# Second layer's loop of a two-layer kernel: product ahead of an older sum, later steps for the heads, another walk on GpSimd, the halving on two engines

## The chip, the cores and the metric

The kernel runs on one core of one Trainium2 chip. The metric is the device time of one execution in microseconds (us), the median of several runs. A profiled execution gives the trace from which the rows below are read; its span runs from the first to the last instruction.

## The reference

Two layers, each `x = x + s * silu(ffn(norm(x)))` with `s` an attention-like branch, on 32 x 256 = 8192 tokens of 128 numbers. The change touches the second layer. There attention is inside a token, between its 16 heads of 8 numbers:

```python
qkv = jnp.einsum('bnm,fm->bnf', x, Wqkv).reshape(b, n, 16, 24)   # x: normed
q, k, v = (qkv[..., :8], qkv[..., 8:16], qkv[..., 16:])
scores = jnp.einsum('bnhd,bngd->bnhg', q, k) / 8.0
attn = jax.nn.softmax(scores, axis=-1)
out = jnp.einsum('bnhg,bngd->bnhd', attn, v).reshape(b, n, -1)
s = jnp.einsum('bni,mi->bnm', out, Wproj) + bproj
# g: 8 experts of three 128x128 layers, weighted by the two best gates
x = x + s * silu(g)
```

## The kernel before, in words

All engines run programs written by hand, in order, joined by semaphores (`b_...` in layer 2). Layer 1 (attention, then experts with gathers) ends at about 480 us; a joint stage of norms and gates follows; layer 2 starts at about 564 us. It works on 16 blocks (`NB`) of 512 tokens, 4 tiles `t` of 128 tokens each; `layer1(i, p)` is one block's body on each engine, blocks 0, 1 and the last two peeled from a loop.

For each tile TensorE (PE) computes q, k and v (`qkv1`, L1332) into PSUM. ScalarE (ACT) copies k and v to SBUF (`copy_kv`, L690 to L693; v is transposed for tiles 0 to 2, so that GpSimd reads it in the order in which it writes). VectorE (DVE) multiplies every head's q with every head's k (`product`, L1038), sums over the 8 numbers (`scores`, L1042), and takes off the maxima (L1046, L1051). ScalarE exponentiates (L681, L677). GpSimd (POOL) multiplies the 256 weights with v: 2048 products for each token (`weigh_v`). For tiles 0 to 2 it walks head, number, other head (L490), its result and v laid out in this order; VectorE sums that over the other head (`sum_av`, L1073). For tile 3 (`NSUM`) it walks other head, head, number (L485): the weight is then repeated over the innermost 8 products; PE sums this one with 16 identity matmuls (`sum_heads`, L1353).

VectorE scales the heads by the softmax sums (`heads_out`, L1082, and for tile 3 `heads_out3`, L1065), PE transposes (`heads_T`, L1191), ScalarE copies (`copy_oT`, L701), PE projects (`project`, L1196 with `wproj_sb`) into bank 0. VectorE halves that and adds half the bias (`half_sp`, L1089); GpSimd multiplies by the gated experts (`add_x`, L510), waits for itself, and adds x (L513). These steps work on blocks one or two behind the tile loop.

The experts are PE matmuls (`hidden1`, L1306, `out1`, L1196), ScalarE ReLUs (L650) and weighting (`weigh_expert`, L657), and GpSimd additions of 512 numbers (`add_expert`, L498). ScalarE writes into two buffers `ysc`, so GpSimd's additions hold ScalarE back once they are two experts late, and ScalarE holds PE.

Of the kernel before, what the change touches and what calls it, by code (L numbers as in the profile page):

```python
# [8 lines left out]
P = 128  # L9
TB = 4  # L10
# [3 lines left out]
H, HD = 16, 8  # L14
# [56 lines left out]
def two_layers(nc, x, w4, wo, w1b, w2, wqkv, wproj, gate, l1, l2, l3, cols, rows, b2, b3, consts, out):  # L71
# [19 lines left out]
    with ctx:  # L91
# [110 lines left out]
        ks, vs1 = (lay(part(TB * P), "p (j c) -> p j c", j=TB) for _ in range(2))  # L202
# [117 lines left out]
        b_sb = signal("b_sb", 1, 1)  # L320
# [112 lines left out]
        def _(pool):  # L433
# [3 lines left out]
            pool.sem_inc(b_sb.sem, 1)  # L437
# [39 lines left out]
            def weigh_v(i, p, t, first):  # L477

                pool.wait_ge(b_a.sem, b_a.at(i, t + 1))
                if t == NSUM:  # L480
                    if not first:
                        pool.wait_ge(b_avp.sem, b_avp.at(i, 0))
                    a_b = A3.rearrange("p (h g) -> p g h", h=H).unsqueeze(3).to_broadcast([P, H, H, HD])
                    v_b = vs1[:, t, :].rearrange("p (g d) -> p g d", g=H).unsqueeze(2).to_broadcast([P, H, H, HD])
                    nc.gpsimd.tensor_tensor(av3.rearrange("p (g h d) -> p g h d", g=H, h=H), a_b, v_b, ALU.mult).then_inc(b_av.sem, 1)  # L485
                else:
                    a = av_of(p, t)
                    a_b = a[:, :, HD, :].unsqueeze(2).to_broadcast([P, H, HD, H])
                    v_b = vs1[:, t, :].rearrange("p (d g) -> p d g", g=H).unsqueeze(1).to_broadcast([P, H, HD, H])
                    nc.gpsimd.tensor_tensor(a[:, :, 0:HD, :], a_b, v_b, ALU.mult).then_inc(b_av.sem, 1)  # L490
# [15 lines left out]
            def add_x(i):  # L506

                pool.wait_ge(b_gy.sem, b_gy.at(i, 1))
                pool.wait_ge(b_sb.sem, b_sb.at(i, 1))
                nc.gpsimd.tensor_tensor(fin, sp1, gy, ALU.mult).then_inc(b_fin.sem, 1)  # L510
                pool.wait_ge(b_fin.sem, b_fin.at(i, 1))
                pool.wait_ge(out_done, i * 16 + 16)
                nc.gpsimd.tensor_tensor(obuf[:, :, :], byt(fin), x_all[:, tiles(i), :], ALU.add).then_inc(b_out.sem, 1)  # L513
# [28 lines left out]
        def _(act):  # L542
# [103 lines left out]

            def relu_hidden(i, n, e, edge=False):
                k = hid(n, e, edge)
                act.wait_ge(b_h.sem, b_h.at(i, k))
                av_((h1s, h2s)[n - 1][e % 2][:, :], banks[4 + k % 2][:, :], ACT.Relu,  # L650
                    bias=col((C_LB1, C_LB2)[n - 1] + e)).then_inc(b_hs.sem, 1)
# [31 lines left out]
            def copy_kv(i, t, first):  # L683
                act.wait_ge(b_qkvp.sem, b_qkvp.at(i, t + 1))
                if not first:
                    act.wait_ge(b_av.sem, b_av.at(i, t + 1 - TB))
                qkv = banks[1 + t % 2][:, 0:3 * P].rearrange("p (h c) -> p h c", h=H)
                v_h = qkv[:, :, 2 * HD:3 * HD]
                if t == NSUM:
                    av_(vs1[:, t, :].rearrange("p (h d) -> p h d", h=H), v_h, ACT.Copy)  # L690
                else:
                    av_(vs1[:, t, :].rearrange("p (d h) -> p d h", h=H), v_h.rearrange("p h d -> p d h"), ACT.Copy)
                av_(ks[:, t, :].rearrange("p (h d) -> p h d", h=H), qkv[:, :, HD:2 * HD], ACT.Copy).then_inc(b_kv.sem, 1)  # L693
# [31 lines left out]
            def layer1(i, p, first=False, last=False):  # L725
                copy_kv(i, 1, first)
                expert_step(i, p, 0, first)
                hidden_step(i, 1)
                copy_wT(i)
                weigh_expert(i, p, 0)  # L730
                exps(i, p, 0, first)
                start_y(i, p, first)
                copy_kv(i, 2, first)
                expert_step(i, p, 2)
                if not first:
                    tanh1(i - 1, 1 - p)
                exps(i, p, 1, first)
# [5 lines left out]
                if not first:  # L743
                    copy_oT(i - 1)
                if not last:
                    copy_kv(i + 1, 0, False)
                expert_step(i, p, 6)
                exps(i, p, 3, first)
                expert_step(i, p, 7, last=last)
# [12 lines left out]
            layer1(0, 0, first=True)  # L762
            with act.Fori(0, (NB - 2) // 2) as r:
                layer1(r * 2 + 1, 1)
                layer1(r * 2 + 2, 0)
            layer1(NB - 1, 1, last=True)
            weigh_expert(NB - 1, 1, E - 1)
            tanh1(NB - 1, 1)
            copy_oT(NB - 1)

        @block.vector
        def _(dve):
# [260 lines left out]
            def product(i, t):  # L1033

                dve.wait_ge(b_kv.sem, b_kv.at(i, t + 1))
                q_b = banks[1 + t % 2][:, 0:3 * P].rearrange("p (h c) -> p h c", h=H)[:, :, 0:HD].unsqueeze(2).to_broadcast([P, H, H, HD])
                k_b = ks[:, t, :].rearrange("p (g d) -> p g d", g=H).unsqueeze(1).to_broadcast([P, H, H, HD])
                v.tensor_tensor(prod.rearrange("p (h g d) -> p h g d", h=H, g=H), q_b, k_b, ALU.mult).then_inc(b_qk.sem, 1)  # L1038
# [29 lines left out]
            def sum_av(i, p, t, first=False):  # L1068

                dve.wait_ge(b_av.sem, b_av.at(i, t + 1))  # L1070
                if t == 0 and not first:
                    dve.wait_ge(b_of.sem, b_of.at(i, 0))
# [11 lines left out]

            def half_sp(i):

                dve.wait_ge(b_s.sem, b_s.at(i, 1))
                dve.wait_ge(b_fin.sem, b_fin.at(i, 0))
                v.scalar_tensor_tensor(byt(sp1), byt(banks[0][:, :]), 0.5, hbp.unsqueeze(1).to_broadcast([P, TB, P]),  # L1089
                                       ALU.mult, ALU.add).then_inc(b_sb.sem, 1)  # L1090
# [34 lines left out]
            def layer1(i, p, before=2):  # L1125

                if before:
                    sum_av(i - 1, 1 - p, 2)
                product(i, 0)
                if before > 1:  # L1130
                    half_sp(i - 2)
# [18 lines left out]

                if before:
                    heads_out3(i - 1)
                sum_av(i, p, 0, not before)
                product(i, 2)
                scores(i, 2)
                maxima(i, 2)
                less_maxima(i, 2)

                sum_av(i, p, 1, not before)
                product(i, 3)  # L1160
# [15 lines left out]
            half_sp(NB - 2)  # L1176
# [5 lines left out]
            half_sp(NB - 1)  # L1182

        @block.tensor
        def _(pe):
# [161 lines left out]
            def sum_heads(i, before):  # L1347

                pe.wait_ge(b_av.sem, b_av.at(i, TB))
                if before > 1:  # L1350
                    pe.wait_ge(b_sb.sem, b_sb.at(i - 1, 1))
# [24 lines left out]
            def layer1(i, p, loads, before=2, last=False):  # L1376
# [88 lines left out]
```

## Time and profile before

| what | us |
|---|---|
| median of 3 runs (1087.85 to 1091.28) | 1089.55 |
| the profiled execution's own time | 1090.98 |
| its span | 1089.2 |
| busy in the span: PE, DVE, ACT, POOL | 961.6, 874.5, 646.3, 656.8 |

The time is what counts; the span leaves out 1.8 us around the instructions. Busy shares over the whole span mix the two layers, so layer 2 is to be read by itself.

### The profile page before, as it was taken

How to read it: one execution, taken by the hardware profiler on the slowest of the kernel's cores; microseconds unless marked ns; L12 is line 12 of the kernel's file. 1: busy time of each engine (PE TensorE's matmuls, PEld its weight loads, DVE VectorE, ACT ScalarE, POOL GpSimd, SP SyncE). 2: the span in 40 equal slices, each digit the busy share in tenths (PEclk: the TensorE clock that was granted, in tenths of full speed). 3: DMA queues.
4: the chain of work that ended last, by engine and by line, in shares of the span. 5: the costliest groups of instructions: out<-in, count | busy, mean ns of one | idle time of the engine just before them, and what ended most of it. 6: DMA issues, size and time to landing. Idle time of an engine off the chain costs nothing.

```text
span 1089.2 us, 20566 instructions
## 1 busy us (share of the span) xinstructions
PE 961.6 (88%) x5740; PEld 731.4 (67%) x5741; DVE 874.5 (80%) x1417; ACT 646.3 (59%) x1725; POOL 656.8 (60%) x399
## 2 busy tenths in 40 slices
PE   0669999799999999972978999999999999999993
PEld 0345555499999999972955666666666666656663
DVE  6858988656666666648579999999999999999992
ACT  1346777444343443433847777778777877777781
POOL 0164555112222222220009899999999999999996
PEclk9879999899999999995569999999999999999997
DMA  9960000001111111116000000000000000000000
GB/s 258 225 185 25 27 27 29 15 24 38 36 36 32 36 34 32 33 31 161 1 2 11 11 21 4 17 20 20 20 20 20 11 9 20 20 20 20 10 11 20
DMA packets 61249, 43.29 MB, mean 40 GB/s; under 512 B 7176, under 2 KB 54674, under 8 KB 61216
## 3 DMA queue, kind: packets, MB, share of 16 engines
q1 hardware_dynamic: 56864, 34.45, 12.8%
q0 software_dynamic: 4352, 8.43, 2.4%
q8 instruction: 17, 0.28, 0.1%
q14 instruction: 16, 0.13, 0.0%
HBM read 21.03 MB, written 17.90 MB: 36 GB/s over the span
## 4 chain that ended last, share of the span: by engine, by line
PE 51%; DVE 32%; issue 7%; POOL 3%; ACT 2%; DMA 2%; SPq 1%; DVEq 0%; POOLq 0%; ACTq 0%
PE bank L1266 12%; PE bank L1277 12%; PE bank L1196 7%; PE bank L1306 7%; DVE work L1042 7%; DVE work L1038 7%; PE bank L1353 5%; DVE work L1073 4%; PE bank L1220 1%; PE bank L1221 1%; DVE bank L1046 1%; DVE work L905 1%; DVE work L903 1%; DVE st_all L784 1%; DVE work L897 1%
## 5 line engine op out<-in xcount | busy, mean ns | idle before, releaser
L490 POOL TENSOR_TENSOR work<-work 128x2048 f32<-128x2048 f32 x48 | 218.1, 4545 | 87.7 <-ACT work L681 87.7
L1306 PE MATMUL bank<-work,l_sb 128*128 128x512 f32 x512 | 246.9, 604 | 15.7 <-ACT work L650 15.1
L474 POOL DMA_INDIRECT gs<-work x72 | 70.1, 973 | 202.2 <-DVE work L963 182.7
L1196 PEld LDWEIGHTS bank<-l_sb,wts 128*128 128x128 f32 x1024 | 133.4, 193 | 60.0 <-issue 43.3
L657 ACT ACTIVATE work<-bank,work 128x128 f32<-128x128 f32 x512 | 147.7, 383 | 31.2 <-POOL work L498 16.7
L498 POOL TENSOR_TENSOR work<-work 128x512 f32<-128x512 f32 x128 | 163.2, 1275 | 3.3 <-ACT work L657 0.6
L1306 PEld LDWEIGHTS bank<-work,l_sb 128*128 128x128 f32 x512 | 88.5, 190 | 103.3 <-issue 48.0
L1042 DVE TENSOR_REDUCE work<-work 128x256 f32<-128x2048 f32 x64 | 145.6, 2275 | 1.2
L1038 DVE TENSOR_TENSOR work<-bank,work 128x2048 f32<-128x2048 f32 x64 | 146.0, 2282 | 0.0
L1266 PE MATMUL bank<-work 128*128 128x128 f32 x1152 | 142.7, 278 | 0.0
L1196 PE MATMUL bank<-l_sb,wts 128*128 128x128 f32 x1024 | 137.2, 277 | 4.0 <-ACT work L657 4.0
L1277 PE MATMUL bank<-wts,work 128*128 x1152 | 140.2, 275 | 0.0
L1266 PEld LDWEIGHTS bank<-work 128*128 128x128 f32 x1152 | 136.9, 195 | 0.0
L1277 PEld LDWEIGHTS bank<-wts,work 128*128 128x128 f32 x1152 | 134.2, 192 | 0.0
L1073 DVE TENSOR_REDUCE work<-work 128x144 f32<-128x2304 f32 x48 | 122.4, 2549 | 4.1 <-POOL work L490 2.9
L609 ACT ACTIVATE work<-bank 128x128 f32<-128x128 f32 x72 | 20.0, 278 | 155.0 <-PE bank L1258 155.0
L650 ACT ACTIVATE work<-bank,cols_sb 128x512 f32<-128x512 f32 x128 | 89.8, 702 | 12.3 <-PE bank L1306 12.0
L650 ACT ACTIVATE wts<-bank,cols_sb 128x512 f32<-128x512 f32 x128 | 90.1, 704 | 5.8 <-PE bank L1306 5.8
L450 POOL DMA_INDIRECT xs<-work x56 | 56.9, 1016 | 53.5 <-DVE work L890 40.1
L953 DVE COPY work<-wts 128x1032 f32 x72 | 50.6, 703 | 47.1 <-issue 46.2
L969 DVE TENSOR_SCALAR work<-bank,work 128x128 f32<-128x128 f32 x288 | 80.8, 344 | 7.0 <-PE bank L1266 4.8
L1191 PE MATMUL bank<-ident,work 128*128 128x128 f32 x256 | 46.0, 320 | 42.9 <-ACT work L644 28.3
(173 smaller groups left out, 1531.8 us busy)
## 6 DMA issues: line engine op xcount, KB each, us to landing
xs<-work SPq DMA_DIRECT2D x8, 580.5 KB, 12.0
work<-xs SPq DMA_DIRECT2D x72, 64.5 KB, 1.8
x_all<-in_x SPq DMA_DIRECT2D x8, 512.0 KB, 7.2
wts<-gs SPq DMA_DIRECT2D x8, 512.0 KB, 7.2
work<-s_all SPq DMA_DIRECT2D x16, 256.0 KB, 2.4
out<-wts SPq DMA_DIRECT2D x16, 256.0 KB, 2.3
wts<-in_w1b SPq DMA_DIRECT2D x1, 2322.0 KB, 17.6
l_sb<-in_l SPq DMA_DIRECT2D x3, 512.0 KB
```

Source lines behind the costliest of these rows:

```text
L490: nc.gpsimd.tensor_tensor(a[:, :, 0:HD, :], a_b, v_b, ALU.mult).then_inc(b_av.sem, 1)
L498: nc.gpsimd.tensor_tensor(y[p], y[p], ysc[e % 2], ALU.add).then_inc(b_ya.sem, 1)
L650: av_((h1s, h2s)[n - 1][e % 2][:, :], banks[4 + k % 2][:, :], ACT.Relu, bias=col((C_LB1, C_LB2)[n - 1] + e)).then_inc(b_hs.sem, 1)
L657: r = av_(ysc[e % 2][:, j * P:(j + 1) * P], banks[6][:, j * P:(j + 1) * P], ACT.Copy, scale=cw[:, tile_of(i, j), e])
L969: r = v.tensor_scalar(hs[b][:, FC + c, :], banks[3 + 2 * b][:, c * P:(c + 1) * P], wc[b][:, 1, FF + c:FF + c + 1], 0.0, ALU.add, ALU.max)
L1038: v.tensor_tensor(prod.rearrange("p (h g d) -> p h g d", h=H, g=H), q_b, k_b, ALU.mult).then_inc(b_qk.sem, 1)
L1042: own_at["scores"] = own.add(v.tensor_reduce(S[t % 2], prod.rearrange("p (s d) -> p s d", d=HD), X, ALU.add))
L1073: v.tensor_reduce(red[:, t], av_of(p, t), X, ALU.add).then_inc(b_avr.sem, 1)
L1196: last = mm(dst[:, j * P:(j + 1) * P], src[:, j * P:(j + 1) * P], rhs, start=True, stop=True)
L1266: last = mm(banks[2 + 2 * b + e][:, c * P:(c + 1) * P], wc[b][:, e, c * P:(c + 1) * P], xsT[b], start=True, stop=True)
L1277: last = mm(banks[6 + b][:, 0:P], hs[b][:, n, :], w2x[:, bass.ds(cl + e, 1), c, :], start=(n == 0), stop=(n == 2 * FC - 1))
L1306: mm(banks[4 + k % 2][:, :], l_sb[n - 1][:, e, :], xT[p] if n == 1 else h1s[e % 2], start=True, stop=True).then_inc(b_h.sem, 1)
```

## The change

VectorE issues a tile's product before the sum of an older tile, and scales the last tile's heads after the third tile's scores. PE transposes the heads after the next block's first qkv, and projects after the last expert. ScalarE copies k and v together, untransposed, into one buffer. GpSimd's walk for tiles 0 to 2 becomes head, other head, number: the weight is repeated over the innermost 8 products, v is read 8 numbers in a row, and each product is written 16 numbers (64 bytes) after the last, since the layout of the result stays. The halving leaves VectorE: ScalarE copies bank 0 with a factor of 0.5 (`copy_sp`), GpSimd adds half the bias in an instruction of its own.

```diff
-        ks, vs1 = (lay(part(TB * P), "p (j c) -> p j c", j=TB) for _ in range(2))
+        kvs = lay(part(TB * 2 * P), "p (j h c) -> p j h c", j=TB, h=H)
...
                     a = av_of(p, t)
-                    a_b = a[:, :, HD, :].unsqueeze(2).to_broadcast([P, H, HD, H])
-                    v_b = vs1[:, t, :].rearrange("p (d g) -> p d g", g=H).unsqueeze(1).to_broadcast([P, H, HD, H])
-                    nc.gpsimd.tensor_tensor(a[:, :, 0:HD, :], a_b, v_b, ALU.mult).then_inc(b_av.sem, 1)
+                    a_b = a[:, :, HD, :].unsqueeze(3).to_broadcast([P, H, H, HD])
+                    v_b = kvs[:, t, :, HD:2 * HD].unsqueeze(1).to_broadcast([P, H, H, HD])
+                    nc.gpsimd.tensor_tensor(a[:, :, 0:HD, :].rearrange("p h d g -> p h g d"), a_b, v_b, ALU.mult).then_inc(b_av.sem, 1)
...
             def add_x(i):
 
+                pool.wait_ge(b_sp.sem, b_sp.at(i, 1))
+                nc.gpsimd.tensor_tensor(byt(sp1), byt(sp1), hbp.unsqueeze(1).to_broadcast([P, TB, P]), ALU.add).then_inc(b_sb.sem, 1)
...
+            def copy_sp(i):
+
+                act.wait_ge(b_s.sem, b_s.at(i, 1))
+                act.wait_ge(b_fin.sem, b_fin.at(i, 0))
+                av_(sp1, banks[0][:, :], ACT.Copy, scale=0.5).then_inc(b_sp.sem, 1)
...
+                av_(kvs[:, t], banks[1 + t % 2][:, 0:3 * P].rearrange("p (h c) -> p h c", h=H)[:, :, HD:3 * HD], ACT.Copy).then_inc(b_kv.sem, 1)
...
                 expert_step(i, p, 0, first)
+                if before > 1:
+                    copy_sp(i - 2)
                 hidden_step(i, 1)
...
-            def half_sp(i):
-
-                dve.wait_ge(b_s.sem, b_s.at(i, 1))
-                dve.wait_ge(b_fin.sem, b_fin.at(i, 0))
-                v.scalar_tensor_tensor(byt(sp1), byt(banks[0][:, :]), 0.5, hbp.unsqueeze(1).to_broadcast([P, TB, P]),
-                                       ALU.mult, ALU.add).then_inc(b_sb.sem, 1)
...
                 if before > 1:
-                    pe.wait_ge(b_sb.sem, b_sb.at(i - 1, 1))
+                    pe.wait_ge(b_sp.sem, b_sp.at(i - 1, 1))
...
-                if before:
-                    heads_T(i - 1)
                 expert_step(i, p, 5)
                 if not last:
                     qkv1(i + 1, 1 - p, 0, loads=loads + p)
+                if before:
+                    heads_T(i - 1)
                 expert_step(i, p, 6)
+                expert_step(i, p, 7, last=last)
                 if before:
                     project(i - 1)
-                expert_step(i, p, 7, last=last)
```

On GpSimd, in the middle of the loop's first block (weighting of tile 1, an expert's sum, then `add_x`), there stood before:

```order
L490 TENSOR_TENSOR work<-work 128x16x128
L496 REGISTER_ALU
L498 TENSOR_TENSOR work<-work 128x512
L510 TENSOR_TENSOR wts<-wts,work 128x512
L512 ISA
L513 ISA
L513 TENSOR_TENSOR wts<-wts,x_all 128x512
```

and now:

```order
L491 TENSOR_TENSOR work<-work 128x16x16x8
L497 REGISTER_ALU
L499 TENSOR_TENSOR work<-work 128x512
L510 TENSOR_TENSOR wts<-wts,work 128x512
L513 TENSOR_TENSOR wts<-wts,work 128x512
L515 ISA
L516 ISA
L516 TENSOR_TENSOR wts<-wts,x_all 128x512
```

The weighting writes in four dimensions where it wrote in three; L510 of now is the added bias, L513 the multiplication that was L510, L516 the addition of x. No register instruction stands between the added bias and the multiplication.

On VectorE, at the loop's head (sum of the block before, product and halving of this one, denominators, scores), there stood before:

```order
L1073 TENSOR_REDUCE work<-work 128x144
L1035 ISA
L1038 TENSOR_TENSOR work<-bank,work 128x2048
L1089 SCALAR_TENSOR_TENSOR wts<-bank,work 128x512
L1054 REGISTER_ALU
L1055 TENSOR_REDUCE work<-work 128x16
L1042 TENSOR_REDUCE work<-work 128x256
```

and now:

```order
L1048 TENSOR_TENSOR work<-bank,work 128x2048
L1080 ISA
L1083 TENSOR_REDUCE work<-work 128x144
L1064 REGISTER_ALU
L1065 TENSOR_REDUCE work<-work 128x16
L1052 TENSOR_REDUCE work<-work 128x256
```

The product goes first, and the halving is gone from VectorE.

## Rows read from the trace of the kernel before

**Rows 1.** Page, part 4: shares of the chain that ended last, by engine.
```profile
PE 51%; DVE 32%; issue 7%; POOL 3%; ACT 2%; DMA 2%; SPq 1%; DVEq 0%; POOLq 0%; ACTq 0%
```

**Rows 2.** Windows of two blocks: length, then busy us of each engine.
```profile
622.47:653.92 31.45, 30.61 (x162) 20.62 (x160) 30.55 (x26) 24.09 (x65) 29.27 (x14) 1.00 0.06 18
906.00:937.70 31.70, 30.86 (x162) 20.56 (x160) 30.71 (x26) 24.05 (x65) 31.27 (x16) 1.00 0.05 17
```

**Rows 3.** Waits of GpSimd from 632.1 to 1079: total us, times, longest.
```profile
POOL wts L513 <- POOL wts L510: 3.4, 12, 0.3
POOL work L490 <- ACT work L681: 1.2, 1, 1.2
```

**Rows 4.** Waits of all engines from 700 to 1000, one row.
```profile
ACT work L657 <- POOL work L498: 12.5, 14, 1.4
```

**Rows 5.** Groups on GpSimd from 632 on, shapes apart: busy us, mean ns.
```profile
L490 POOL TENSOR_TENSOR work<-work 128x2048 f32<-128x2048 f32 x42 | 190.9, 4545 | 1.2 <-ACT work L681 1.2
L498 POOL TENSOR_TENSOR work<-work 128x512 f32<-128x512 f32 x112 | 142.8, 1275 | 2.2
L485 POOL TENSOR_TENSOR wts<-work 128x2048 f32<-128x2048 f32 x14 | 57.2, 4083 | 0.0
L510 POOL TENSOR_TENSOR wts<-wts,work 128x512 f32<-128x512 f32 x16 | 20.5, 1284 | 1.7 <-DVE wts L1089 1.7
```

**Rows 6.** Timeline of GpSimd: start, duration, [idle before].
```profile
632.05 4.55 POOL L490 TENSOR_TENSOR work<-work 128x2048 f32<-128x2048 f32 x1 [1.20 <-ACT work L681]
...
655.97 4.08 POOL L485 TENSOR_TENSOR wts<-work 128x2048 f32<-128x2048 f32 x1
660.02 1.26 POOL L498 TENSOR_TENSOR work<-work 128x512 f32<-128x512 f32 x1
...
676.51 1.27 POOL L510 TENSOR_TENSOR wts<-wts,work 128x512 f32<-128x512 f32 x1
678.05 1.28 POOL L513 TENSOR_TENSOR wts<-wts,x_all 128x512 f32<-128x512 f32 x1 [0.28 <-POOL wts L510]
...
1024.58 1.26 POOL L510 TENSOR_TENSOR wts<-wts,work 128x512 f32<-128x512 f32 x1
1025.92 1.26 POOL L513 TENSOR_TENSOR wts<-wts,x_all 128x512 f32<-128x512 f32 x1
```

**Rows 7.** Timeline of VectorE, block 2: halving, denominators, heads_out3, third scores.
```profile
627.13 0.68 DVE L1089 SCALAR_TENSOR_TENSOR wts<-bank,work 128x512 f32<-128x512 f32 x1
627.73 0.41 DVE L1055 TENSOR_REDUCE work<-work 128x16 f32<-128x256 f32 x1
...
637.79 0.29 DVE L1065 TENSOR_TENSOR work<-bank,work 128x128 f32<-128x128 f32 x1 [0.58 <-PE bank L1353]
...
642.90 2.29 DVE L1042 TENSOR_REDUCE work<-work 128x256 f32<-128x2048 f32 x1
```

**Rows 8.** Timeline of ScalarE and PE, block 2: exponentials, copies, the last qkv.
```profile
631.56 0.42 ACT L681 ACTIVATE work<-work 128x256 f32<-128x256 f32 x1 [0.70 <-DVE work L1051]
631.88 0.58 ACT L715 ACTIVATE work<-bank 128x512 f32<-128x512 f32 x1
632.36 0.27 ACT L692 ACTIVATE work<-bank 128x128 f32<-128x128 f32 x1
...
632.67 0.70 ACT L650 ACTIVATE work<-bank,cols_sb 128x512 f32<-128x512 f32 x1
...
646.41 0.81 PE L1332 MATMUL bank<-wqkv_sb,work 128*128 128x384 f32 x2
```

**Rows 9.** Timeline of the tail, all engines.
```profile
1066.85 4.06 POOL L485 TENSOR_TENSOR wts<-work 128x2048 f32<-128x2048 f32 x1
...
1077.11 1.27 POOL L504 TENSOR_TENSOR work<-work 128x512 f32<-128x512 f32 x1
...
1079.20 0.69 DVE L1089 SCALAR_TENSOR_TENSOR wts<-bank,work 128x512 f32<-128x512 f32 x1 [2.60 <-PE bank L1196]
1080.04 1.26 POOL L510 TENSOR_TENSOR wts<-wts,work 128x512 f32<-128x512 f32 x1 [1.66 <-DVE wts L1089]
```

More of the change, by code:

```diff
@@ L319, in two_layers @@
         b_gy = signal("b_gy", 1, 1)
-        b_sb = signal("b_sb", 1, 1)
+        b_sp = signal("b_sp", 1, 1)
+        b_sb = signal("b_sb")
         b_fin = signal("b_fin", 1, 1)
@@ L436, in _ @@
             pool.sem_inc(b_gy.sem, 1)
-            pool.sem_inc(b_sb.sem, 1)
+            pool.sem_inc(b_sp.sem, 1)
             pool.sem_inc(out_done, 16)
@@ L483, in weigh_v @@
                     a_b = A3.rearrange("p (h g) -> p g h", h=H).unsqueeze(3).to_broadcast([P, H, H, HD])
-                    v_b = vs1[:, t, :].rearrange("p (g d) -> p g d", g=H).unsqueeze(2).to_broadcast([P, H, H, HD])
+                    v_b = kvs[:, t, :, HD:2 * HD].unsqueeze(2).to_broadcast([P, H, H, HD])
                     nc.gpsimd.tensor_tensor(av3.rearrange("p (g h d) -> p g h d", g=H, h=H), a_b, v_b, ALU.mult).then_inc(b_av.sem, 1)
@@ L686, in copy_kv @@
                     act.wait_ge(b_av.sem, b_av.at(i, t + 1 - TB))
[L687 to L693, printed above, removed]
+                av_(kvs[:, t], banks[1 + t % 2][:, 0:3 * P].rearrange("p (h c) -> p h c", h=H)[:, :, HD:3 * HD], ACT.Copy).then_inc(b_kv.sem, 1)
             def copy_xT(i):
@@ L723, in exp_gate, with layer1 @@
                 av_(gw[1], gw[0], ACT.Exp).then_inc(b_ex, 1)
-            def layer1(i, p, first=False, last=False):
+            def layer1(i, p, before=2, last=False):
+                first = not before
                 copy_kv(i, 1, first)
                 expert_step(i, p, 0, first)
+                if before > 1:
+                    copy_sp(i - 2)
                 hidden_step(i, 1)
@@ L742, in layer1 @@
                 expert_step(i, p, 5)
-                if not first:
-                    copy_oT(i - 1)
                 if not last:
@@ L747, in layer1 @@
                 expert_step(i, p, 6)
+                if not first:
+                    copy_oT(i - 1)
                 exps(i, p, 3, first)
@@ L761, in _ @@
             relu_hidden(0, 1, 0, edge=True)
-            layer1(0, 0, first=True)
-            with act.Fori(0, (NB - 2) // 2) as r:
+            layer1(0, 0, before=0)
+            layer1(1, 1, before=1)
+            with act.Fori(1, (NB - 2) // 2) as r:
+                layer1(r * 2, 0)
                 layer1(r * 2 + 1, 1)
-                layer1(r * 2 + 2, 0)
+            layer1(NB - 2, 0)
             layer1(NB - 1, 1, last=True)
             weigh_expert(NB - 1, 1, E - 1)
+            copy_sp(NB - 2)
             tanh1(NB - 1, 1)
             copy_oT(NB - 1)
+            copy_sp(NB - 1)
         @block.vector
@@ L1036, in product @@
                 q_b = banks[1 + t % 2][:, 0:3 * P].rearrange("p (h c) -> p h c", h=H)[:, :, 0:HD].unsqueeze(2).to_broadcast([P, H, H, HD])
-                k_b = ks[:, t, :].rearrange("p (g d) -> p g d", g=H).unsqueeze(1).to_broadcast([P, H, H, HD])
+                k_b = kvs[:, t, :, 0:HD].unsqueeze(1).to_broadcast([P, H, H, HD])
                 v.tensor_tensor(prod.rearrange("p (h g d) -> p h g d", h=H, g=H), q_b, k_b, ALU.mult).then_inc(b_qk.sem, 1)
@@ L1071, in sum_av @@
                 if t == 0 and not first:
-                    dve.wait_ge(b_of.sem, b_of.at(i, 0))
+                    dve.wait_ge(b_of.sem, b_of.at(i, -1))
                 v.tensor_reduce(red[:, t], av_of(p, t), X, ALU.add).then_inc(b_avr.sem, 1)
@@ L1125, in layer1 @@
             def layer1(i, p, before=2):
+                product(i, 0)
                 if before:
                     sum_av(i - 1, 1 - p, 2)
-                product(i, 0)
-                if before > 1:
-                    half_sp(i - 2)
                 if before:
@@ L1149, in layer1 @@
                 less_maxima(i, 1)
+                product(i, 2)
+                sum_av(i, p, 0, not before)
+                scores(i, 2)
                 if before:
                     heads_out3(i - 1)
-                sum_av(i, p, 0, not before)
-                product(i, 2)
-                scores(i, 2)
                 maxima(i, 2)
                 less_maxima(i, 2)
+                product(i, 3)
                 sum_av(i, p, 1, not before)
-                product(i, 3)
                 scores(i, 3)
@@ L1175, in _ @@
             sum_av(NB - 1, 1, 2)
-            half_sp(NB - 2)
             denominators3(NB - 1)
@@ L1181, in _ @@
             heads_out3(NB - 1)
-            half_sp(NB - 1)
         @block.tensor
```

## The prediction

> **What bounds the kernel now.** The change lies in layer 2, so I read that stage alone. The chain that ended last points at PE and VectorE and gives GpSimd 3% [rows 1]. It is no measure of slack: where three engines are almost tied it follows whichever ended a wait last. So I read next the busy time of single blocks. In the block from 622 PE and VectorE are busy 30.61 and 30.55 of 31.45 us and GpSimd 29.27; in the one from 906 GpSimd has the most, 31.27 of 31.70 [rows 2]. Third, the waits: from 632 to 1079 GpSimd waits only 1.2 us for another engine, once, and 3.4 us in twelve waits for itself [rows 3]. An engine that never waits for another one sets the pace. The others wait for it: ScalarE's weighting waited 14 times, 12.5 us, for GpSimd's expert sums [rows 4], and behind ScalarE stand PE's next matmuls.
>
> The pace follows from two starts of the tile-3 weighting, 655.97 and 1066.85 [rows 6, 9]: 410.88 us for 13 blocks, 31.61 each. From GpSimd's last idle moment (632.05) to the end [rows 6], what is added to its queue is added to the time, and what is taken off comes off, until PE or VectorE is reached; PE's 30.6 busy leave about 0.85 a block for that.
>
> **What the change costs, part by part.**
>
> VectorE loses the halving, 0.60 us from its start to the next one's (627.13 to 627.73), and the wait of 0.58 before `heads_out3` [rows 7]. Both are worth nothing while GpSimd sets the pace. Were it not there, VectorE and PE would run up to 0.85 a block faster (second rival).
>
> GpSimd gets an addition of half the bias, 512 numbers, 16 times. A 512-sum takes 1.275 [rows 5]; the multiplication behind it waits for its result. The same pair stands there already, L510 and L513: in the loop 1.54 from start to start (676.51 to 678.05), in the peeled blocks 1.34 (1024.58 to 1025.92) [rows 6]. In the loop register instructions stand between the two; between the new addition and its multiplication there are none, as the order shows. So I take 1.34, with 1.54 as the other end. One of the 16, for the last block but one, falls into the 1.66 for which GpSimd waits in the tail [rows 9]; the other 15 are on the path: 15 x 1.34 = 20.1 us (23.1 at the dear end).
>
> GpSimd's walk changes for three tiles a block; from 632 on there are 42 of them, at 4.545 each [rows 5]. No row shows the new walk. Nearest is the tile-3 weighting: as many products, the weight repeated over the innermost eight, v read eight in a row, as the new walk has it, and 4.083 [rows 5]. It differs in what it writes, one run of 2048, where the new one writes every 16th number. I take 4.083, since the operands read are alike. Saved: 42 x (4.545 - 4.083) = 19.4 us. The ends are far apart. Cheap end: the step between the two rows, 0.46, once more, since the weights too now come from neighbouring places, gives 3.62. Dear end: the dearest rate that any row has for one number on GpSimd, that of a 512-sum, four times 1.275 = 5.10, should every write that jumps cost time of its own. Each 0.1 us on this walk is 4.2 us of the total.
>
> The Trainium skill (GPSIMD Engine Reference, Elementwise — side-by-side cycle accounting) holds against any saving: two inputs share a read port, about 2.5 cycles an element are the floor, and 4497 ns are measured for 2048 numbers. By it the new walk could save 42 x 0.05 = 2 us, and the sum would be an estimated 17 us slower. The row of the tile-3 weighting, 4083 ns in 14 instructions, lies below that floor [rows 5], so here the rule doesn't hold; the sum goes by the row.
>
> Before saturation: GpSimd's last idle time, 1.20, ended when ScalarE's exponentials (631.56) came, which had waited 0.70 for VectorE [rows 6, 8]. VectorE is earlier by the 0.60 of the halving and by waits it no longer has; ScalarE can use 0.70 of it. I take 0.7, ends 0 and 1.2.
>
> ScalarE gets a copy of 512 numbers, about 0.58, and its two copies of k and v, 0.31 together (632.36 to 632.67), become one of 256 [rows 8]; I cost that at nothing, since a 256-exponential took 0.32 to the next start. It is busy 24 of 31.5 us [rows 2], and its idle time hides the 0.6. Without that cover the ReLUs queued behind the copy would be 0.6 late, and PE with them. In the tail it stands in place of VectorE's 0.69 [rows 8, 9]: 0.1 gained.
>
> The moved steps cost nothing if their results still come in time. `heads_out3` comes after the third scores, which ended at 645.2 and come earlier by the 0.3 and 0.6 that now stand behind them: it ends at about 644.6. PE's new place for the transposes is behind the qkv of 646.41 to 647.2 [rows 7, 8]: 2.6 us of slack. If `heads_out3` were later than that, the ReLU-bound matmuls behind the transposes would wait. The product ahead of the older sum changes no total on VectorE; it lets a late GpSimd product be waited for after 2.3 us of other work.
>
> Sum: +20.1 - 19.4 - 0.7 - 0.1 = -0.1 us. The profiled execution would take 1090.98 - 0.1 = 1090.9; it was 1.4 above the median of the runs, so for a median I expect 1089.55 - 0.1, rounded 1089.5: no change. The two large terms cancel to within their errors; break-even is a walk of about 4.09.
>
> **The rivals.**
>
> *The walk costs more because it writes scattered numbers (slower).* Place: the 42 weightings. What speaks for it: no GpSimd row in this trace writes anything but runs, and the read side alone explains the 4.083. Against: reads, two for each product, should bind before the one write does. At the old price, 4.545, the time is 1089.5 + 19.4 = 1109 (the case that the page's floor above makes); at 5.10 it is 1089.5 + 42 x 1.02 = 1132. It decides above a walk of 4.17. The Trainium skill (SBUF — State Buffer, Door 1: The DMA port swizzle) speaks for it: memory has lines of 16 bytes, and each access that crosses to a new line pays; here every write does. Its page on GpSimd (GPSIMD Engine Reference, Performance pitfalls for Q7 kernels) has the price for reads only, 2.9 cycles for 1.9; at that ratio the walk would be an estimated 6.2 and the time near 1180. No run here shows a write of this kind.
>
> *The walk is cheaper than tile 3's, and PE sets the pace (faster).* For it: the weights are now read from neighbouring places, where tile 3's jump 16 numbers every eight products; and what VectorE gives up (the 0.60, the 0.58) is then real, since nothing else holds the loop. Against: the one row that is near. At 3.81 GpSimd's queue needs 31.61 + 1.34 - 3 x 0.735 = 30.75, which is PE's busy time and a small handover; below that PE holds it. The floor is 1089.5 - 42 x (4.083 - 3.81) = 1078; half way there 1082.
>
> *VectorE's relief shows at once, because GpSimd isn't the bound.* The chain speaks for it. The waits speak against it [rows 3]. It would give the same 1078, and I count it with the faster case.
>
> **How the numbers follow.** A measurement of this kernel can tell about 0.3%, 3.3 us. The forecast (a walk within 0.1 of tile 3's) has 0.38, of which 0.24 stay within 0.3%, 0.07 fall on either side; its own range is 1085 to 1095, with the 3 us between the ends of the added pair. The faster rivals together have 0.35, as the weights' nearer reads are seen in the code; the dear walk has 0.27, 0.13 of it around the old price, the rest above. Together: faster 0.42, same 0.24, slower 0.34. The low end is 1079, near the floor. The high end is a walk of 4.6, 1112; a dearer one, with 0.14, is left out, as is what lies under the floor.
>
> **What would show it.** Right: the new weighting near 4.08, the added bias near 1.28 with its multiplication 1.34 behind, still no wait of GpSimd for others from 632 on, and more waits of VectorE and PE than before, since they are now ahead. The block pace would stay at 31.6. Wrong: a weighting off 4.08 by more than 0.1, which moves the time by 4 us each; or GpSimd idle in every block, which would mean that PE, or the copy on ScalarE in front of its ReLUs, holds the loop; or transposes that wait for `heads_out3`.

## The result, and the profile after

The changed kernel takes 1076.04 us (median of 5 runs, 1075.2 to 1076.89) beside 1089.55 before: a ratio of 0.9877 [0.9862, 0.9891], 13.5 us or 1.2% faster. That is below the range of the prediction (1079 to 1112) and below the floor of 1078 that it named.

The page of the changed kernel: busy time of each engine over its span of 1073.4 us, and the chain that ended last.

```profile
PE 953.1 (89%) x5740; PEld 732.0 (68%) x5741; DVE 858.2 (80%) x1401; ACT 653.0 (61%) x1677; POOL 640.2 (60%) x415
...
PE 61%; DVE 13%; issue 8%; POOL 7%; SPq 3%; ACT 3%; DMA 3%; DVEq 0%; ACTq 0%; POOLq 0%
```

GpSimd's busy time fell by 16.6 us although it has 16 instructions more. The chain names it a little more often than before (7% for 3%, [rows 1]) and still doesn't point at it. The groups on GpSimd in layer 2, shapes apart, show where its time went (L491 is the weighting of tiles 0 to 2, L486 that of tile 3, L510 the added bias):

```profile
L491 POOL TENSOR_TENSOR work<-work 128x2048 f32<-128x2048 f32 x48 | 181.1, 3773 | 87.3 <-ACT work L690 87.3
L499 POOL TENSOR_TENSOR work<-work 128x512 f32<-128x512 f32 x128 | 163.4, 1277 | 5.2 <-ACT work L666 2.5
L486 POOL TENSOR_TENSOR wts<-work 128x2048 f32<-128x2048 f32 x16 | 65.1, 4072 | 1.8 <-ACT work L686 1.8
L510 POOL TENSOR_TENSOR wts<-wts,work 128x512 f32<-128x512 f32 x16 | 20.5, 1282 | 0.4 <-ACT wts L654 0.4
```

The new walk takes 3.773 where the old one took 4.545 and where the prediction put 4.083 [rows 5]. Tile 3's weighting, which the change leaves alone, is where it was (4.072).

The waits of GpSimd from 632 to 1074 (total us, times, longest), all of them:

```profile
POOL wts L516 <- POOL wts L513: 4.2, 12, 0.6
POOL wts L510 <- ACT wts L654: 0.4, 1, 0.4
POOL work L499 <- ACT work L666: 0.4, 1, 0.4
```

As before [rows 3], it waits for itself and for next to nothing else, so it still sets the pace. What it now makes wait stands in the same view of all engines from 632 to 1060:

```profile
ACT work L666 <- POOL work L499: 35.9, 29, 2.4
...
DVE work L1083 <- POOL work L491: 11.3, 12, 2.9
DVE work L1075 <- PE bank L1352: 8.5, 1, 8.5
```

ScalarE waits 35.9 us for expert sums over these 428 us (16.4 in the same stretch of the kernel before, of which [rows 4] shows 300 us), VectorE 11.3 for weightings (2.9 before). `heads_out3` (L1075), which waited 0.58 in the block of [rows 7], no longer waits in the loop; its one wait of 8.5 is in the tail.

The timeline of GpSimd around the added bias, a block of the loop (start, duration):

```profile
883.27 1.27 POOL L499 TENSOR_TENSOR work<-work 128x512 f32<-128x512 f32 x1
884.51 1.27 POOL L510 TENSOR_TENSOR wts<-wts,work 128x512 f32<-128x512 f32 x1
885.92 1.28 POOL L513 TENSOR_TENSOR wts<-wts,work 128x512 f32<-128x512 f32 x1
887.50 1.27 POOL L516 TENSOR_TENSOR wts<-wts,x_all 128x512 f32<-128x512 f32 x1 [0.30 <-POOL wts L513]
```

The bias costs 885.92 - 884.51 = 1.41 from start to start, near the 1.34 taken from the peeled pair [rows 6]; with register instructions between, L513 to L516 still takes 1.58.

From one start of the tile-3 weighting to another nine blocks later (711.84 and 988.50) the pace is 30.74 us a block; before, ten blocks (687.58 and 1004.03) give 31.65. GpSimd's queue, worked out from that pace and the durations, is 31.65 + 1.41 - 3 x 0.772 = 30.74, which is what was measured.

Two windows of one block each, an early and a later one (length, then busy us of PE, PE's weight loads, VectorE, ScalarE, GpSimd):

```profile
626.71:656.80 30.09, 30.09 (x162) 20.75 (x161) 29.92 (x25) 24.74 (x62) 29.12 (x16) 1.00 0.06 20
865.55:896.26 30.71, 30.35 (x160) 20.66 (x160) 29.68 (x26) 24.43 (x64) 30.11 (x18) 1.00 0.06 18
```

In the early block PE is busy without a gap and a block takes 30.09. PE's own need is therefore about 30.1, not the 30.61 to 30.86 for which it counted as busy before [rows 2]: the busy time of an engine that waits now and then comes out too long. VectorE's own need stands in the early blocks too, where it waits for nothing, between two starts of `heads_out3`:

```profile
608.72 0.28 DVE L1075 TENSOR_TENSOR work<-bank,work 128x128 f32<-128x128 f32 x1
...
638.39 0.28 DVE L1075 TENSOR_TENSOR work<-bank,work 128x128 f32<-128x128 f32 x1
```

That is 29.67. Four limits lie close together: GpSimd's queue, PE, VectorE, and a fourth one that the experiments found.

### The profile page after: what moved, and what is told of

Read it like the earlier page. It is cut to its first block, busy times and chain, and to the rows that moved or that the text cites. A ratio compares the mean times of both kernels' runs of the same rounds, so it can differ in the third digit from the quotient of the medians.

```text
span 1073.4 us, 20394 instructions
## 1 busy us (share of the span) xinstructions
PE 953.1 (89%) x5740; PEld 732.0 (68%) x5741; DVE 858.2 (80%) x1401; ACT 653.0 (61%) x1677; POOL 640.2 (60%) x415
## 4 chain that ended last, share of the span: by engine, by line
PE 61%; DVE 13%; issue 8%; POOL 7%; SPq 3%; ACT 3%; DMA 3%; DVEq 0%; ACTq 0%; POOLq 0%
PE bank L1305 13%; PE bank L1265 12%; PE bank L1276 12%; PE bank L1195 11%; PE bank L1352 5%; POOL work L499 3%; PE bank L1331 2%; DMA xs<-work 2%; ACT work L666 2%; SPq L373 2%; POOL work L491 2%; PE bank L1220 1%; PE bank L1219 1%; PE bank L1190 1%; DVE st_all L794 1%
## 5 line engine op out<-in xcount | busy, mean ns | idle before, releaser
L1305 PE MATMUL bank<-work,l_sb 128*128 128x512 f32 x512 | 243.7, 598 | 3.2 <-ACT work L659 3.2
L491 POOL TENSOR_TENSOR work<-work 128x2048 f32<-128x2048 f32 x48 | 181.1, 3773 | 87.3 <-ACT work L690 87.3
L666 ACT ACTIVATE work<-bank,work 128x128 f32<-128x128 f32 x512 | 146.3, 369 | 53.7 <-POOL work L499 35.9
L1305 PEld LDWEIGHTS bank<-work,l_sb 128*128 128x128 f32 x512 | 89.9, 191 | 76.9 <-issue 56.8
L1083 DVE TENSOR_REDUCE work<-work 128x144 f32<-128x2304 f32 x48 | 122.3, 2548 | 11.3 <-POOL work L491 11.3
L659 ACT ACTIVATE work<-bank,cols_sb 128x512 f32<-128x512 f32 x128 | 89.9, 702 | 32.2 <-PE bank L1305 31.9
L659 ACT ACTIVATE wts<-bank,cols_sb 128x512 f32<-128x512 f32 x128 | 90.4, 706 | 8.9 <-PE bank L1305 8.9
```

The lines of the kernel that those rows point to most:

```text
L491: nc.gpsimd.tensor_tensor(a[:, :, 0:HD, :].rearrange("p h d g -> p h g d"), a_b, v_b, ALU.mult).then_inc(b_av.sem, 1)
L666: r = av_(ysc[e % 2][:, j * P:(j + 1) * P], banks[6][:, j * P:(j + 1) * P], ACT.Copy, scale=cw[:, tile_of(i, j), e])
L1083: v.tensor_reduce(red[:, t], av_of(p, t), X, ALU.add).then_inc(b_avr.sem, 1)
L1305: mm(banks[4 + k % 2][:, :], l_sb[n - 1][:, e, :], xT[p] if n == 1 else h1s[e % 2], start=True, stop=True).then_inc(b_h.sem, 1)
```

## The experiments

| run | kernel | us | ratio to the kernel before, 95% | us a block |
|---|---|---|---|---|
| e1 | changed, old walk | 1112.98 | 1.0191 [1.0169, 1.0212] | 33.08 |
| e2 | before, new walk only | 1089.23 | 0.9973 [0.9963, 0.9982] | 31.45 |
| e3 | changed, halving on VectorE | 1071.15 | 0.9813 [0.9797, 0.983] | 30.36 |
| e5 | changed, tile 3 walked the new way too | 1074.16 | 0.9835 [0.982, 0.9849] | 30.40 |
| e6 | changed, all moved steps put back | 1092.5 | 0.9998 [0.9987, 1.0009] | 31.46 |
| e7 | changed, only `heads_out3` put back | 1084.62 | 0.9925 [0.9908, 0.9941] | 31.08 |
| e8 | changed, only sums put back ahead of products | 1080.26 | 0.9894 [0.9877, 0.991] | 30.73 |
| e10 | e3 and e5 together | 1072.43 | 0.9816 [0.9794, 0.9837] | 30.36 |
| e11 | changed, only transposes and projection put back | 1078.83 | 0.987 [0.9854, 0.9889] | 30.73 |
| e12 | changed, once more | 1078.76 | 0.9872 [0.9856, 0.9889] | 30.72 |

The kernel before took 1092.36 to 1092.96 beside these runs, so they are compared by ratio. The pace is that of 9 or 10 blocks, between starts of the tile-3 weighting. e4 and e9 are GpSimd alone.

**The first theory** was GpSimd's queue: the walk's price is the whole gain. Its rival: VectorE's relief and the order.

**e1, the old walk.** It undoes the walk, and the joint copy with it:

```diff
-a_b = a[:, :, HD, :].unsqueeze(3).to_broadcast([P, H, H, HD])
-v_b = kvs[:, t, :, HD:2 * HD].unsqueeze(1).to_broadcast([P, H, H, HD])
+a_b = a[:, :, HD, :].unsqueeze(2).to_broadcast([P, H, HD, H])
+v_b = vs1[:, t, :].rearrange("p (d g) -> p d g", g=H).unsqueeze(1).to_broadcast([P, H, HD, H])
...
```

> The changed kernel with the old walk on GpSimd for tiles 0 to 2 (and the separate, transposed copies of k and v that it needs); all else as changed. Queue theory (GpSimd's queue sets the pace, the walk is what brought the time down): each of 42 weightings costs 4.545 instead of 3.773 us, so 1076 + 42 x 0.772 = 1108 us, 19 us slower than the kernel before, with block pace near 33. Order theory (the moved steps and VectorE's relief brought the time down): 1076 to 1080 us.

Measured 1.0191, 33.08 a block. The walk among GpSimd's groups:

```profile
L491 POOL TENSOR_TENSOR work<-work 128x2048 f32<-128x2048 f32 x48 | 217.8, 4538 | 86.1 <-ACT work L690 86.1
```

All waits of GpSimd from 632 to 1090:

```profile
POOL wts L516 <- POOL wts L513: 4.2, 12, 0.6
POOL work L491 <- ACT work L690: 0.4, 1, 0.4
```

The queue holds: 31.65 + 1.41 = 33.06. With the old walk, all that VectorE and PE gain is worth nothing.

**e2, the new walk only**, in the kernel before (with the joint copy that it needs):

```diff
-nc.gpsimd.tensor_tensor(a[:, :, 0:HD, :], a_b, v_b, ALU.mult).then_inc(b_av.sem, 1)
+nc.gpsimd.tensor_tensor(a[:, :, 0:HD, :].rearrange("p h d g -> p h g d"), a_b, v_b, ALU.mult).then_inc(b_av.sem, 1)
...
```

> The kernel before with the new walk alone (k and v copied together and untransposed, as it needs); order and halving as before. Queue theory: GpSimd needs 31.61 - 3 x 0.772 = 29.3 us a block and waits in every block; what is left is the loop of VectorE, ScalarE and PE in the old order, 31.45 in the block from 622 of the kernel before, so 1087 us or a little less: the walk alone brings little, because the next bound lies 0.16 us below. Order theory: no change, 1089.5, for another reason. If PE's own busy time were the next bound: 1070 to 1078.

Measured 0.9973: of the 2.3 us that each block's queue lost, 0.2 reached the time. Waits of GpSimd and of VectorE, 632 to 1060:

```profile
POOL work L490 <- ACT work L681: 18.0, 14, 1.5
POOL wts L485 <- ACT work L677: 10.8, 13, 1.1
...
DVE work L1059 <- PE bank L1347: 6.9, 14, 0.6
```

GpSimd now waits in every block, for ScalarE's exponentials, and VectorE for PE at `heads_out3` (L1059 here): another limit of 31.45 lay just under GpSimd's 31.61. The walk's price alone isn't the gain; the first theory was short of a second bound.

**e3, the halving back on VectorE**, with its bias, in one instruction; ScalarE's copy and GpSimd's addition are gone:

```diff
-av_(sp1, banks[0][:, :], ACT.Copy, scale=0.5).then_inc(b_sp.sem, 1)
...
-nc.gpsimd.tensor_tensor(byt(sp1), byt(sp1), hbp.unsqueeze(1).to_broadcast([P, TB, P]), ALU.add).then_inc(b_sb.sem, 1)
...
+v.scalar_tensor_tensor(byt(sp1), byt(banks[0][:, :]), 0.5, hbp.unsqueeze(1).to_broadcast([P, TB, P]),
+                       ALU.mult, ALU.add).then_inc(b_sb.sem, 1)
```

> The changed kernel with the halving and the bias back on VectorE in one instruction (after the older sum at the block's head), without ScalarE's copy and GpSimd's addition. Queue theory: GpSimd loses 1.41 us a block (30.7 to 29.3), VectorE gains 0.6 (29.8 to 30.4) and becomes the pace at about 30.4 to 30.5, with 1.3 less in the tail: 1070 to 1073 us. Order theory: VectorE's 0.6 come back on the path, 14 x 0.6: 1084 us.

Measured 0.9813, with e10 the fastest. GpSimd's waits for other engines' work in the loop, 632 to 1060, one row:

```profile
POOL work L490 <- ACT work L681: 14.5, 14, 1.2
```

A window of two blocks, columns as above:

```profile
772.27:833.00 60.73, 60.63 (x321) 41.28 (x320) 60.28 (x51) 48.37 (x123) 57.76 (x32) 1.00 0.06 18
```

GpSimd has slack; PE and VectorE are both busy nearly throughout. Which of them holds the loop shows in the starts of `heads_out3` (L1062 here), early and late, and in who waits for VectorE (632 to 1060):

```profile
610.88 0.28 DVE L1062 TENSOR_TENSOR work<-bank,work 128x128 f32<-128x128 f32 x1
...
641.15 0.28 DVE L1062 TENSOR_TENSOR work<-bank,work 128x128 f32<-128x128 f32 x1
...
853.62 0.28 DVE L1062 TENSOR_TENSOR work<-bank,work 128x128 f32<-128x128 f32 x1
...
884.07 0.28 DVE L1062 TENSOR_TENSOR work<-bank,work 128x128 f32<-128x128 f32 x1
...
ACT work L681 <- DVE work L1048: 23.3, 39, 0.9
```

VectorE takes 30.27 from the first blocks on, 0.60 more than without the halving (29.67), and later 30.27 and 30.45 in turn; from 632 to 1040 it waits for no engine. PE starts at 30.09 a block here too (one tile's q, k and v at 626.98 and 657.07) and then falls back to VectorE's pace. So VectorE holds the loop, as expected, and the halving lies on its path. GpSimd with the bias is slower still: the move of the halving cost 0.0064 of 1090, 7 us, where it was made.

**e4, walks alone.** GpSimd by itself on the shapes of the kernel; the whole of the reference's computation is left out. Eight forms, four times each:

```diff
+tt(a_out.rearrange("p h d g -> p h g d"), a_in.unsqueeze(3).to_broadcast(B), v16gd.unsqueeze(1).to_broadcast(B), ALU.mult)
+tt(flat[:, :].rearrange("p (h g d) -> p h g d", g=H, h=H), w2.unsqueeze(3).to_broadcast(B), v16gd.unsqueeze(1).to_broadcast(B), ALU.mult)
+tt(flat[:, :], w[:, :], u[:, :], ALU.mult)
...
```

> Leaves out the whole computation: GpSimd alone multiplies 2048 numbers for each token in eight ways of walking, four times each, with no other engine at work. If the write's jumps cost nothing and the nearness of the repeated weights is what is cheaper than tile 3's walk: old 4.5, tile 3's 4.1, new 3.8, the new reads with a write in one run 3.8, tile 3's reads with a jumping write 4.1, two inputs in runs and a run written 4.5, the same with a jumping write 4.5. If it is the jumping write that is cheap (and not the weights' nearness): the new reads with a run written 4.1, tile 3's reads with a jumping write 3.8, runs read and a jumping write 4.2. If the repeated weight is what counts: two full inputs 4.5, all with a repeated weight 4.1 or less.

Groups on GpSimd (busy us, mean ns): two full runs written jumping (L85) and as a run (L82), the same with v in pieces of eight (L89), the old walk (L62), tile 3's reads written jumping (L78) and as tile 3 does (L66), the new walk (L70), and its reads written as a run (L74):

```profile
L85 POOL TENSOR_TENSOR av<-w,u 128x2048 f32<-128x2048 f32 x4 | 18.2, 4558 | 0.3
L82 POOL TENSOR_TENSOR flat<-w,u 128x2048 f32<-128x2048 f32 x4 | 18.0, 4492 | 0.3
L89 POOL TENSOR_TENSOR flat<-w,v 128x2048 f32<-128x2048 f32 x4 | 18.0, 4492 | 0.3
L62 POOL TENSOR_TENSOR av<-av,v 128x2048 f32<-128x2048 f32 x4 | 17.9, 4476 | 0.3
L78 POOL TENSOR_TENSOR av<-w,v 128x2048 f32<-128x2048 f32 x4 | 16.3, 4064 | 0.3
L66 POOL TENSOR_TENSOR flat<-w,v 128x2048 f32<-128x2048 f32 x4 | 16.1, 4023 | 0.3
L70 POOL TENSOR_TENSOR av<-av,v 128x2048 f32<-128x2048 f32 x4 | 14.9, 3735 | 0.3
L74 POOL TENSOR_TENSOR flat<-w,v 128x2048 f32<-128x2048 f32 x4 | 14.9, 3730 | 0.3
```

Writes that jump 64 bytes cost 0.005 to 0.07 us in 2048: the dear rival is out. The gain lies in the reads, and the new walk's reads are 0.29 cheaper than tile 3's.

**e5, tile 3 walked the new way too** (head, other head, number; the result's layout stays):

```diff
-a_b = A3.rearrange("p (h g) -> p g h", h=H).unsqueeze(3).to_broadcast([P, H, H, HD])
-v_b = kvs[:, t, :, HD:2 * HD].unsqueeze(2).to_broadcast([P, H, H, HD])
+a_b = A3.rearrange("p (h g) -> p h g", h=H).unsqueeze(3).to_broadcast([P, H, H, HD])
+v_b = kvs[:, t, :, HD:2 * HD].unsqueeze(1).to_broadcast([P, H, H, HD])
...
```

> The changed kernel with tile 3's weighting also walked head, other head, number (its result's layout stays, so it writes runs of 8). Queue theory with nearness as the reason of the cheap walk: the instruction falls from 4.07 to about 3.8, GpSimd's queue from 30.7 to 30.4 a block, 14 x 0.3 = 4 us less, 1072 us. Order theory: no change, 1076 us. If the walk's price hangs on something else, the instruction stays at 4.07 and the time too.

Measured 0.9835, about 4.5 us under the changed kernel by the ratios. Tile 3's weighting:

```profile
L486 POOL TENSOR_TENSOR wts<-work 128x2048 f32<-128x2048 f32 x16 | 59.9, 3742 | 1.8 <-ACT work L686 1.8
```

It saves 0.33 a block, and the pace fell by 0.34: in the changed kernel GpSimd's queue is on the path.

**e6, the old order.** All moved steps go back; the new walk and the halving's new engines stay:

```diff
+                product(i, 0)
...
-                product(i, 2)
-                sum_av(i, p, 0, not before)
-                scores(i, 2)
...
+                sum_av(i, p, 0, not before)
+                product(i, 2)
+                scores(i, 2)
...
+                if before:
+                    heads_T(i - 1)
```

> The changed kernel (new walk, halving on ScalarE and GpSimd) with the old order of all that was moved: sum ahead of product, heads of tile 3 scaled before the first sum, transposes after the fifth expert, projection ahead of the last. Queue theory: GpSimd's queue is unchanged, 30.7 a block, and the old loop without the halving runs at 31.45 - 0.6 = 30.85 at best, so 1076 to 1079 us. Order theory: most of the 13.5 us go, 1085 us or more.

Measured 0.9998: no gain at all, though VectorE is without its halving and the walk is cheap. Waits of VectorE and PE, 632 to 1060:

```profile
DVE work L1075 <- PE bank L1352: 15.3, 14, 1.2
...
PE bank L1305 <- ACT work L659: 10.9, 14, 0.9
```

Single instructions in the timeline, VectorE's and PE's, with the idle time before each in brackets:

```profile
857.75 0.29 DVE L1075 TENSOR_TENSOR work<-bank,work 128x128 f32<-128x128 f32 x1 [1.18 <-PE bank L1352]
...
873.54 0.42 DVE L1061 TENSOR_TENSOR work<-work,bank 128x256 f32<-128x256 f32 x1
875.04 1.98 PE L1305 MATMUL bank<-work,l_sb 128*128 128x512 f32 x4 [0.79 <-ACT work L659]
...
889.20 0.29 DVE L1075 TENSOR_TENSOR work<-bank,work 128x128 f32<-128x128 f32 x1 [0.98 <-PE bank L1352]
```

My expectation failed, and this shows the second bound. The 14 waits before `heads_out3` take 15.3 us where they took 6.9 in e2, which differs from this kernel only in where the halving is done and in how many blocks of ScalarE's loop are peeled: 0.60 more each, which is what the halving took [rows 7]. VectorE waited away what it gained. The waits say how the circle closes: VectorE waits at `heads_out3` for PE's sums (L1352); behind that line stand sums, products and scores of tiles 2 and 3; ScalarE's exponential waits for those (L686 on L1061, 2.4 at most); the ReLUs stand behind that exponential, PE's matmuls wait for the ReLUs (L1305 on L659), and PE's next sums stand behind those. VectorE's part takes 873.54 - 857.75 = 15.79, the way back through ScalarE and PE 889.20 - 873.54 = 15.66, together 31.45, and e2 has the same two parts. The halving doesn't lie on them. The block of 31.45 in [rows 2] is this circle: the kernel before, too, ran at 31.45 in its early blocks, before GpSimd held it at 31.65.

**e7, only `heads_out3` put back** before the third product:

```diff
+                if before:
+                    heads_out3(i - 1)
...
-                if before:
-                    heads_out3(i - 1)
```

> The changed kernel with one line moved back: VectorE scales tile 3's heads before the third product, as before the change; all else as changed. Loop theory (VectorE's wait there for PE's identity sums closes a loop VectorE, ScalarE, PE, VectorE of 31.45 us a block, and the line's new place opens it): the whole gain goes, 1.00 of the time before, with a wait of about 1.2 us of this line in each block. If other moved steps opened the loop as well (products first, later transposes and projection): the time stays within 4 us of the changed kernel, 0.988 to 0.991.

Measured 0.9925, between the two: I expected the whole gain to go, and over half of it stays. The timeline of VectorE has the wait again:

```profile
858.40 0.29 DVE L1075 TENSOR_TENSOR work<-bank,work 128x128 f32<-128x128 f32 x1 [1.19 <-PE bank L1352]
...
873.81 0.42 DVE L1061 TENSOR_TENSOR work<-work,bank 128x256 f32<-128x256 f32 x1
...
889.47 0.29 DVE L1075 TENSOR_TENSOR work<-bank,work 128x128 f32<-128x128 f32 x1 [1.00 <-PE bank L1352]
```

The place of this one line is worth 31.08 - 30.74 = 0.34 us a block, 0.5% of the time. e6 has 0.38 a block more. The circle shows where: the way back is 15.66 in both, so the place of the transposes holds none of it, and VectorE's part is 15.41 here for 15.79 in e6. That is the order of sums and products. In this stretch each of the two products takes 2.20 to the next start when the older sum follows it (e7), 2.31 when its own scores do (e6), and `heads_out3` 0.21 for 0.33: most of the difference.

**e8, the sums ahead of the products again**, `heads_out3` left late:

```diff
-                product(i, 2)
                 sum_av(i, p, 0, not before)
+                product(i, 2)
...
```

> The changed kernel with the three older sums put back ahead of the products on VectorE; all else as changed. Loop theory: this order lies off the loop and GpSimd still sets the pace, so VectorE only waits more for GpSimd's products (11.3 us in the changed kernel): within 2 us of the changed kernel, 0.987 to 0.990 of the time before. If the order of sums and products is what opened the loop: 0.995 to 1.00.

Measured 0.9894, pace 30.73, as the changed kernel. Waits of VectorE, 632 to 1060:

```profile
DVE work L1083 <- POOL work L491: 8.1, 13, 0.9
```

Once the circle is open at `heads_out3`, VectorE has slack and the order of sums and products costs nothing.

**e9, weights alone.** GpSimd by itself again, the reference's computation left out. It takes apart the two ways in which the new walk's reads differ from tile 3's: weights from neighbouring places or 16 numbers apart, v the same for a run of weights or going forth with them:

```diff
+far, near = w2.rearrange("p h g -> p g h"), w2
+forth, same = v16gd.unsqueeze(1).to_broadcast(B), v16gd.unsqueeze(2).to_broadcast(B)
+tt(flat_g, far.unsqueeze(3).to_broadcast(B), same, ALU.mult)
+tt(flat_h, near.unsqueeze(3).to_broadcast(B), forth, ALU.mult)
+tt(flat_h, far.unsqueeze(3).to_broadcast(B), forth, ALU.mult)
+tt(flat_g, near.unsqueeze(3).to_broadcast(B), same, ALU.mult)
...
+tt(flat_h, w[:, 0:H].unsqueeze(2).unsqueeze(3).to_broadcast(B), forth, ALU.mult)
```

> Leaves out the whole computation: GpSimd alone, 2048 products for each token, runs written in every case, in eight ways of reading, four times each: weights 16 numbers apart or neighbours (far, near), v's eight numbers the same for 16 groups or going forth (same, forth). If the weights' nearness makes the difference between 4.02 and 3.73 us: far same 4.02, near forth 3.73, far forth 4.02, near same 3.73. If it is v going forth: far forth 3.73, near same 4.02. Then near forth with v's eights close together, with the two inputs swapped, with one weight for 128 products, and two full runs (4.49). If a price per new weight is paid, one weight for 128 products is cheaper than 3.73; if a repeated input costs little only as the first one, the swapped form is dearer.

Groups: far and same (L67), far and forth (L73), near and forth (L70), near and same (L76), near and forth with the two inputs swapped (L82), one weight for 128 products (L85):

```profile
L67 POOL TENSOR_TENSOR flat<-w,v 128x2048 f32<-128x2048 f32 x4 | 16.1, 4024 | 0.3
L73 POOL TENSOR_TENSOR flat<-w,v 128x2048 f32<-128x2048 f32 x4 | 16.1, 4023 | 0.3
...
L70 POOL TENSOR_TENSOR flat<-w,v 128x2048 f32<-128x2048 f32 x4 | 14.9, 3727 | 0.3
L76 POOL TENSOR_TENSOR flat<-w,v 128x2048 f32<-128x2048 f32 x4 | 14.9, 3724 | 0.3
...
L82 POOL TENSOR_TENSOR flat<-v,w 128x2048 f32<-128x2048 f32 x4 | 14.8, 3704 | 0.3
L85 POOL TENSOR_TENSOR flat<-w,v 128x2048 f32<-128x2048 f32 x4 | 14.4, 3606 | 0.3
```

Of the two ways only the weights' places matter: 4.02 far, 3.73 near, whatever v does. The repeated input is cheap as the second one too (3.70).

**e10, e3 and e5 together.**

```diff
+v.scalar_tensor_tensor(byt(sp1), byt(banks[0][:, :]), 0.5, hbp.unsqueeze(1).to_broadcast([P, TB, P]),
+                       ALU.mult, ALU.add).then_inc(b_sb.sem, 1)
...
+a_b = A3.rearrange("p (h g) -> p h g", h=H).unsqueeze(3).to_broadcast([P, H, H, HD])
```

> The changed kernel with the halving in one VectorE instruction (as in the run with the halving back there) and tile 3's new walk. Each alone gave 0.981 and 0.9835. Queue theory: with the halving on VectorE, GpSimd waits in every block and PE is busy without a gap, so a cheaper walk of tile 3 brings nothing more: 0.980 to 0.982, not 0.977.

Measured 0.9816: nothing over e3. GpSimd merely waits longer for ScalarE (19.0 us in 14 waits, 14.5 in e3). VectorE again waits for no engine in the loop, at the same 30.36: it is the bound there.

**e11, only the transposes and the projection put back**, ScalarE's copy of the heads with them:

```diff
+                if before:
+                    heads_T(i - 1)
...
-                if before:
-                    heads_T(i - 1)
...
```

> The changed kernel with PE's transposes of the heads ahead of the sixth expert and the projection ahead of the eighth, as before the change (and ScalarE's copy between them moved along); VectorE's order as changed. In the changed kernel's trace the scaling of tile 3's heads ends at 912.85 and the transposes' old place comes at about 914.4: 1.5 us of slack, so if only the place of the scaling opened the loop, the time stays within 2 us of the changed kernel. If the later transposes and projection were needed too (the scaled heads come too late in the early blocks, where PE runs ahead): 3 to 8 us slower.

**e12, the changed kernel once more**, the same kernel without an edit, beside e11:

> The changed kernel itself, on the same chip as the run with the early transposes, so that the two can be set side by side: 0.988 of the time before, layer 2 from its first product to the end 512 us as in the first profile, whatever the first layer takes.

0.987 and 0.9872, with the same pace: the later transposes and projection aren't needed in this kernel. e12 also repeats the main result.

## Why the prediction was wrong

**The step that failed is the walk's term, 42 x (4.545 - 4.083) = 19.4.** The walk takes 3.773, so the term is 42 x 0.772 = 32.4, 13.0 more. With the bias at 15 x 1.41 = 21.2 instead of 20.1, and the small terms, which no run took apart, as they were, the sum is 21.2 - 32.4 - 0.8 = -12.0 us beside -13.5 measured, whose interval is -15.0 to -11.9. The size of one term explains the miss. I took the operands to be read as tile 3's are. They are not: in tile 3 each new weight lies 16 numbers from the last, here beside it (e9: 4.02 and 3.73). I saw that and put it into the cheap end and the second rival, where it belonged in the sum. The doubt that pulled the other way, writes that jump, was unfounded (e4).

**Right: GpSimd sets the pace**, before and after. e1 lost what its queue gained, e5 won what its queue lost, and the queue's sum is the measured 30.74. Its waits for other engines showed it both times; the chain did not.

**Right, but for half of the reason: the halving's and `heads_out3`'s 0.60 and 0.58 are worth nothing while GpSimd paces.** e6 adds that the halving would have been worth nothing without GpSimd too, since it lies off the circle. The rival that VectorE's relief shows at once is out.

**Wrong: the bound behind GpSimd.** I named PE at 30.75, from its busy time, and a floor of 1078. The next bound was the circle through `heads_out3`, at 31.45 a block, 0.16 under GpSimd (e2, e6); behind it VectorE with the halving at 30.36 (e3, e10), then PE at about 30.1, lower than its busy time before had said. "The product ahead of the older sum changes no total on VectorE" was wrong as well: it took 0.38 off VectorE's part of the circle (e7 beside e6). The later `heads_out3` opens the circle altogether, and without the new order the cheap walk gives 0.3% (e2) or, with the bias on GpSimd, nothing (e6). With `heads_out3` late, neither the order of sums and products nor the later transposes hold anything, each put back alone (e8, e11).

**The bias's price was near, and its place a loss.** 1.41 for 1.34 is 1 us. But with the cheap walk and the open circle VectorE with the halving takes 30.36 a block (e3), and GpSimd with the bias 30.74: 7 us in all. The change without this part, at 0.9813, beats both kernels. The halving isn't free there, since VectorE then sets the pace; what a third place for it could still gain, down to PE's 30.1, no run here shows.

## What to carry to other kernels

Where two bounds lie within a percent, a gain can need both parts at once, and one alone looks worthless (e2); so after naming the engine that never waits, look for a wait that comes back in every block on the others, and follow it round until it closes. When a price is taken from a near row, compare every operand's addresses between the two, and put a difference seen in the code into the sum, not only into the range. Busy shares don't rank engines this close; the blocks in which an engine runs ahead and waits for nothing give its own pace. Before a step moves, set the queues side by side as they will be after the other parts of the change: VectorE with the halving 30.36, GpSimd with the bias 30.74.

## What the runs showed of the hardware that I had not expected

The price of a GpSimd product of 2048 numbers went with how the repeated input, the weights, moves: 4492 ns for two full runs, 4023 with the weight repeated eight times and 64 bytes on at each change, 3730 with it going to the next number, 3606 with it changing every 128 products (e4, e9). How the other input went made next to nothing (4492 in pieces of eight as well, e4; 3727 and 3724 with near weights, e9). The Trainium skill (GPSIMD Engine Reference, Elementwise — side-by-side cycle accounting) measures 4497 ns for an addition of 2048 numbers and takes its rate for the floor of two inputs; e4 agrees for two full runs (4492) and not for a repeated input.

Jumping writes were all but free: 4558 to 4492, 4064 to 4023 and 3735 to 3730 ns (e4). The Trainium skill (SBUF — State Buffer, Door 1: The DMA port swizzle) has each access to a new 16-byte line pay; no such price shows in these writes, while reads that jump 64 bytes cost 0.29 us in 256 jumps (e9).

PE's busy time shrank when it was kept fed: 30.61 in a block of 31.45 before [rows 2], 30.09 in one of 30.09 after, for as many matmul records (162) and at a granted clock of 1.00, the upper of its two levels, in both.

VectorE started the next instruction 2.20 us after a product when that instruction was another tile's sum, 2.31 when it was the product's own scores (e7, e6).
